# Attention scores of a two-layer kernel: one plain fp32 product per head instead of three fp32r products

## The chip, the cores and the metric

The kernel runs on one core of one Trainium2 chip. The metric is the device time of one execution in microseconds (us). A profiled execution gives the trace from which all rows below are taken.

## The reference, cut to what matters

Two layers, each with a cross attention and a feed-forward block, on x of 8 batches x 128 tokens x 256 channels and a context of 8 x 128 x 128. Each attention has 16 heads of width 128:

```python
x = x + xattn(layernorm(x), ctx, ...)     # layer 0
x = x + ffn_28_experts_top6(layernorm(x), ...)
x = x + xattn(layernorm(x), ctx, ...)     # layer 1
x = x + ffn_7_experts_top2(layernorm(x), ...)

# xattn
q = rmsnorm((h @ Wq).reshape(B, Sq, H, D), gq)
k = rmsnorm((c @ Wk).reshape(B, Skv, H, D), gk)
v = (c @ Wv).reshape(B, Skv, H, D)
scores = einsum('bqhd,bkhd->bhqk', q, k) / sqrt(D)
out = einsum('bhqk,bkhd->bqhd', softmax(scores), v)
return out.reshape(B, Sq, H * D) @ Wo
```

All inputs are fp32. The expert choice of the feed-forward blocks hangs on the attention's result.

## The kernel before, in words

Everything lives in on-chip memory: `R` is one large buffer of type fp32r, `F` one of fp32, both cut into overlapping regions by hand. fp32r is the type that TensorE reads with reduced precision. To keep fp32 accuracy, nearly every product is made as three fp32r products (`mm3`, lines 242 to 246): an operand is split into a high part (its value rounded to fp32r) and a low part (the rest), and high x high (line 244), high x low (245) and low x high (246) are summed in PSUM. The high part is a copy with a type change, the low part a subtraction. The routed experts of layer 0 use plain fp32 products instead (lines 1071 and 1088).

An attention layer is a pipeline over 32 units: 8 batches x 4 groups of 4 heads. Each engine has its own program, written out by hand in one order (`at_pe`, `at_act`, `at_dve`, `at_pool`); engines wait for each other by semaphores that count units. In step t the stages work on different units: Q and K products on unit t, squares (SQ) on t-1, transposes of q and k (TR) on t-2, scores (SC) on t-3, transposes of the probabilities (PT) on t-4, the product with the context (PC) on t-5, the output product (OUT) on t-6. So a layer has 3 steps in which the pipeline fills before the first scores, and 6 in which it drains.

TensorE's order in one step: scores of four heads (12 products of 128x128, line 513), transposes of q (521) and k (526), in some steps a transpose of the layernorm of another batch (358 or 981), output products (544, twelve of 128x256), the product with the context (554, three of 128x512), the transposes of the probabilities (562), Q (578, six of 128x512) and K (588, three of 128x512).

Around the scores:
- TensorE transposes q and k of a unit into two PSUM banks, after waiting until the split of the unit before is done (lines 519 and 524).
- ScalarE copies the turned q out as `qTH` (line 609). VectorE makes `kTH` with the gains multiplied in (706), `qTL` (708) and `kTL` (710). All four are buffered once; ScalarE and VectorE wait for the scores of the unit before (`s_done`).
- TensorE's scores wait for `qT_l` and `kT_l`, and until the exponentials of the unit before have read the scores' bank (lines 509 to 511).
- VectorE takes the maximum of the scores (685), GpSimd multiplies it by the scale of q (782), ScalarE makes the exponentials with their sums (617, four a unit), VectorE their reciprocal (723), GpSimd the division (807).
- In the same step VectorE also sums the squares (696, 698, 700), splits the turned probabilities (740) and the context product (728), and GpSimd makes the power -1/2 (788) and scales k (790). At the start of a batch GpSimd copies the context (255), VectorE subtracts (661 and 665), ScalarE copies the layernorm's parts (598, 599); in some steps of layer 1 VectorE adds up the experts' results and makes the next layernorm (946 to 990).
- While the pipeline fills, VectorE also splits weights (438, 452) between its steps.

Of the kernel before, what the change touches and what calls it, by code (L numbers as in the profile page):

```python
# [12 lines left out]
F32R = mybir.dt.float32r  # L13
BF16 = mybir.dt.bfloat16
U32 = mybir.dt.uint32
ALU = mybir.AluOpType
# [3 lines left out]
P = 128  # L20
# [5 lines left out]
HG = 4  # L26
# [22 lines left out]
def wait(eng, sem, count):  # L49

    if isinstance(count, int) and count <= 0:
        return
    eng.wait_ge(sem, count)


def f(ap):

    return ap.bitcast(FP32)


def program(nc, d):
    ctx = ExitStack()
    with ctx:
        def sb(name, shape, dt=FP32):
            return ctx.enter_context(nc.sbuf_tensor(name + "_sb", shape, dt))
# [4 lines left out]
        def sems(prefix, names):  # L70

            return {n: sem(f"{prefix}_{n}") for n in names.split()}
# [4 lines left out]
        ctxN = sb("ctxN", [P, TILES, P])  # L77
        ident = sb("ident", [P, P])
        small = sb("small", [P, 1328])
        R = sb("R", [P, 29696], F32R)  # L80
        F = sb("F", [P, 15280])
        ps = ctx.enter_context(nc.psum_tensor("ps", [P, 8, 512], FP32))
        xs_d = nc.dram_tensor("xs", (TILES * P, XROW), FP32, kind="Internal").ap()
        yt_d = nc.dram_tensor("yt", (TOP0 * TOK, DIM), FP32, kind="Internal").ap()
# [29 lines left out]
        for L in range(2):  # L114
# [9 lines left out]
            for g_ in range(NG):  # L124
                for wk, wv in ((WkH[L], wvH[L]), (WkL[L], wvL[L])):
# [5 lines left out]
        ctH, ctL, cnH, cnL = (m.take(P) for _ in range(4))  # L131
        pTH, pTL, pcH, pcL = (m.take(HG, P) for _ in range(4))
        qk_r = m.at
        qTH, qTL, kTH, kTL = (m.take(HG, P) for _ in range(4))

        m = Cut(R, tail_r)
        hotP = [m.take(TOP0, P) for _ in range(2)]
# [23 lines left out]
        probs = [w.take(HG, P) for _ in range(2)]  # L161
        q_sq, k_sq = w.take(HG, P), w.take(HG, P)
        xn_one = w.take(DIM)
        w = Cut(F, slot_at[1])
        first = [w.take(DIM) for _ in range(4)]
        wv_raw = [w.take(HEADS, P), Cut(F, HEADS * DIM).take(HEADS, P)]
# [17 lines left out]
        w = Cut(F)  # L184
# [42 lines left out]
        ident_ready, const_ready, gqk_ready = sem("ident_ready"), sem("const_ready"), sem("gqk_ready")  # L227
        stored = sem("stored")
        LN = sems("ln", "bn mv eps rstd xn tr h l")
        U = sems("at", "q_done k_done q_sq k_sq red eps rms k_sc qT_tr kT_tr qT_h qT_l kT_h kT_l s_done nmax nbias p_exp rinv "  # L230
                 "p_norm pT_tr pT_h pT_l pc_done pc_h pc_l o_done x_s ct_h ct_l cn_h cn_l x_add")
        AT = [{**U, **sems(f"at{k}", "wqk_in0 wqk_in1 wvo_in0 wvo_in1 wvo_h wvo_l mh ml m_mm wqk_h wq_l wk_l")} for k in range(2)]
        AT[0]["wvo_l2"] = sem("at0_wvo_l2")
# [8 lines left out]
        def mm3(pe, out, lH, lL, rH, rL, start, stop):  # L242

            nc.tensor.matmul(out, lH, rH, start=start, stop=False, skip_group_check=True)  # L244
            nc.tensor.matmul(out, lH, rL, start=False, stop=False, skip_group_check=True)  # L245
            return nc.tensor.matmul(out, lL, rH, start=False, stop=stop, skip_group_check=True)  # L246
# [125 lines left out]
        def heads(bank):  # L372
            return ps[:, bank, :].rearrange("p (h n) -> p h n", h=HG)
# [126 lines left out]
        def at_pe(L, after):  # L500
            S, eng = AT[L], nc.tensor

            def step(t, b, g_):
                if b == 0:
                    wait(eng, S["ml"], (0, 0, 4, 8)[g_])
                u = unit(L, t, g_, SC)
                if u:
                    n = u[0]
                    eng.wait_ge(S["qT_l"], n + 1)
                    eng.wait_ge(S["kT_l"], n + 1)  # L510
                    wait(eng, S["p_exp"], n)
                    for i in range(HG):
                        last = mm3(eng, heads(SB)[:, i, :], qTH[:, i, :], qTL[:, i, :], kTH[:, i, :], kTL[:, i, :], True, True)
                    last.then_inc(S["s_done"], 1)
                u = unit(L, t, g_, TR)
                if u:
                    n, ug, par = u
                    eng.wait_ge(S["q_sq"], n + 1)
                    wait(eng, S["qT_l"], n)
                    for i in range(HG):  # L520
                        last = nc.tensor.transpose(heads(QTB)[:, i, :], q_tok[par][:, i, :], ident[:])  # L521
                    last.then_inc(S["qT_tr"], 1)
                    eng.wait_ge(S["k_sc"], n + 1)
                    wait(eng, S["kT_l"], n)
                    for i in range(HG):
                        last = nc.tensor.transpose(heads(KTB)[:, i, :], k_tok[par][:, i, :], ident[:])  # L526
                    last.then_inc(S["kT_tr"], 1)
                w_ = whole(b, g_, 3)
                if w_ is not None and b < TILES:
                    eng.wait_ge(S["k_sq"], t + L * UNITS)  # L530
                    ln1_turn(L + 1, w_)
                t2 = ahead(L, t, 0)
                if t2 is not None:
                    eng.wait_ge(S["k_sq"], t + L * UNITS)
                    ln2_turn(t2)
                u = unit(L, t, g_, OUT)
                if u:
                    n, ug, par = u
                    eng.wait_ge(S["pc_l"], n + 1)
                    if ug == 0:  # L540
                        wait(eng, S["x_add"], L * TILES + b + (g_ - OUT) // NG)
                    for i in range(HG):
                        hd = ug * HG + i
                        last = mm3(eng, ps[:, AB, 0:DIM], pcH[:, i, :], pcL[:, i, :], MH[L][:, hd, :], ML[L][:, hd, :],
                                   hd == 0, hd == HEADS - 1)
                    last.then_inc(S["o_done"], 1)
                u = unit(L, t, g_, PC)
                if u:
                    n, ug, par = u
                    eng.wait_ge(S["pT_l"], n + 1)  # L550
                    wait(eng, S["pc_l"], n)
                    if ug == 0:
                        eng.wait_ge(S["cn_l"], L * TILES + b + (g_ - PC) // NG + 1)
                    mm3(eng, ps[:, PCB, :], cnH, cnL, pTH.rearrange("p h n -> p (h n)"),
                        pTL.rearrange("p h n -> p (h n)"), True, True).then_inc(S["pc_done"], 1)
                u = unit(L, t, g_, PT)
                if u:
                    n, ug, par = u
                    eng.wait_ge(S["p_norm"], n + 1)
                    wait(eng, S["pT_l"], n)  # L560
                    for i in range(HG):
                        last = nc.tensor.transpose(heads(PTB)[:, i, :], probs[par][:, i, :], ident[:])  # L562
                    last.then_inc(S["pT_tr"], 1)
                if whole(b, g_, 3) == TILES - 2:
                    eng.wait_ge(S["k_sq"], (L + 1) * UNITS)
                    ln1_turn(L + 1, TILES - 2)
                u = unit(L, t, g_, 0)
                if u:
                    n = u[0]
                    if b == 0:  # L570
                        eng.wait_ge(S["wq_l"], g_ + 1)
                        eng.wait_ge(S["wk_l"], g_ + 1)
                    if g_ == 0:
                        eng.wait_ge(S["x_s"], L * TILES + b + 1)
                        eng.wait_ge(S["ct_l"], L * TILES + b + 1)
                    wait(eng, S["q_sq"], n)
                    for ch in range(CH):
                        last = mm3(eng, ps[:, QB, :], xsH[L][:, ch, :], xsL[L][:, ch, :], WqH[L][g_][:, ch, :], WqL[L][g_][:, ch, :],
                                   ch == 0, ch == CH - 1)
                    last.then_inc(S["q_done"], 1)  # L580
                    wait(eng, S["k_sq"], n)
                    w_ = whole(b, g_, 3)
                    if w_ is not None:
                        eng.wait_ge(LN["l"], (L + 1) * TILES + w_ + 1)
                    t2 = ahead(L, t, 0)
                    if t2 is not None:
                        eng.wait_ge(L2["l"], t2 + 1)
                    mm3(eng, ps[:, KB, :], ctH, ctL, WkH[L][g_], WkL[L][g_], True, True).then_inc(S["k_done"], 1)
            at_steps(eng, step, after)

        def at_act(L, after):
# [9 lines left out]
            def step(t, b, g_):  # L601
# [3 lines left out]
                if u:  # L605
                    n = u[0]
                    eng.wait_ge(S["qT_tr"], n + 1)
                    wait(eng, S["s_done"], n)
                    nc.scalar.copy(qTH, heads(QTB)).then_inc(S["qT_h"], 1)
                u = unit(L, t, g_, SC)  # L610
                if u:
                    n, ug, par = u
# [43 lines left out]
        def at_dve(L, after):  # L656
# [10 lines left out]
            def step(t, b, g_):  # L667
# [34 lines left out]
                if u:  # L702
                    n = u[0]
                    eng.wait_ge(S["kT_tr"], n + 1)
                    wait(eng, S["s_done"], n)
                    nc.vector.tensor_scalar(kTH, heads(KTB), gqk[:, L:L + 1], None, ALU.mult).then_inc(S["kT_h"], 1)  # L706
                    eng.wait_ge(S["qT_h"], n + 1)
                    nc.vector.tensor_tensor(qTL, heads(QTB), f(qTH), ALU.subtract).then_inc(S["qT_l"], 1)
                    eng.wait_ge(S["kT_h"], n + 1)
                    nc.vector.scalar_tensor_tensor(kTL, heads(KTB), gqk[:, L:L + 1], f(kTH), ALU.mult,  # L710
                                                   ALU.subtract).then_inc(S["kT_l"], 1)
                w_ = whole(b, g_, 3)
                if w_ is not None:
                    ln1_low(L + 1, w_)
# [1100 lines left out]
```

## Time and profile before

| | us |
|---|---|
| runs shown | 993.87, 995.80, 1434.49 |
| their median | 995.8 |
| profiled execution | 991.34 |
| its span | 989.6 |
| TensorE busy (products) | 858.4 |
| VectorE busy | 674.8 |
| ScalarE busy | 578.2 |
| GpSimd busy | 542.5 |

In the profile PE is TensorE's products, PEld its weight loads, which overlap products, DVE VectorE, ACT ScalarE, POOL GpSimd; L513 is line 513 of the kernel. A row of a timeline has the start, the duration, the engine, the line, the operation with its output and input, a count, and in brackets the engine's idle time before it and what ended that. A product's duration is longer than the step to the next one, as products are pipelined: the step is read from two starts. The products of `mm3` all stand at lines 244 to 246, whoever calls it.

### The profile page before, as it was taken

The numbers are of one execution on the slowest core, as the hardware profiler recorded it, in microseconds if no ns is written. First come the engines' busy times: TensorE is split into PE (matmuls) and PEld (weight loads), VectorE is DVE, ScalarE is ACT, GpSimd is POOL, SyncE is SP. The second block draws the span as 40 slices with busy tenths as digits, with TensorE's granted clock in tenths as the row PEclk, the third lists the DMA queues.
The fourth block names the chain that finished last, engine by engine and source line by source line (L and its number), as shares of the span: only waits on it lengthen the run. The fifth ranks groups of instructions, "written<-read, shape, count | busy, mean of one in ns | idle before, by whom it ended". The sixth has DMA issues, their size and how long they took to land.

```text
span 989.6 us, 18176 instructions
## 1 busy us (share of the span) xinstructions
PE 858.4 (87%) x5086; PEld 716.4 (72%) x5086; DVE 674.8 (68%) x1459; ACT 578.2 (58%) x1462; POOL 542.5 (55%) x579
## 2 busy tenths in 40 slices
PE   4799999999826888888878847999999998899997
PEld 3689999998724555555555636888888987788886
DVE  6989888988474343433323368899999984776765
ACT  4888888887324333333323347887888873555552
POOL 4765665656102666556556456767666655546440
PEclk9999999999855999999999979999999999899999
DMA  9220000000011444554450041111001001101001
GB/s 315 83 72 7 2 5 7 6 7 6 6 32 51 143 130 146 152 163 140 156 195 13 2 128 33 33 34 32 1 1 65 2 1 33 33 33 64 32 0 42
DMA packets 38923, 59.62 MB, mean 60 GB/s; under 512 B 7718, under 2 KB 28204, under 8 KB 38832
## 3 DMA queue, kind: packets, MB, share of 16 engines
q1 hardware_dynamic: 31631, 45.23, 14.4%
q0 software_dynamic: 7200, 13.31, 4.3%
q8 instruction: 41, 0.67, 0.3%
q14 instruction: 51, 0.41, 0.1%
HBM read 78.79 MB, written 12.04 MB: 92 GB/s over the span
## 4 chain that ended last, share of the span: by engine, by line
PE 72%; DVE 13%; issue 7%; ACT 4%; DMA 3%; SPq 1%; POOL 1%; DVEq 0%; POOLq 0%; ACTq 0%
PE ps L244 15%; PE ps L246 15%; PE ps L245 15%; PE ps L1071 10%; PE ps L1088 6%; PE ps L562 2%; PE ps L521 2%; PE ps L526 2%; PE ps L1079 2%; PE ps L1058 2%; DMA F_sb<-wo 1%; DVE R_sb L397 1%; DVE R_sb L706 1%; DVE R_sb L710 1%; ACT R_sb L1113 1%
## 5 line engine op out<-in xcount | busy, mean ns | idle before, releaser
L244 PE MATMUL ps<-R_sb 128*128 128x256 f32 (+3 forms) x1064 | 356.1, 335 | 29.7 <-DVE R_sb L728 5.0
L246 PE MATMUL ps<-R_sb 128*128 128x256 f32 (+3 forms) x1064 | 344.5, 324 | 0.0
L245 PE MATMUL ps<-R_sb 128*128 128x256 f32 (+3 forms) x1064 | 344.2, 324 | 0.0
L244 PEld LDWEIGHTS ps<-R_sb 128*128 128x128 f32 (+1 forms) x1064 | 205.4, 193 | 53.8 <-issue 16.3
L246 PEld LDWEIGHTS ps<-R_sb 128*128 128x128 f32 (+1 forms) x1064 | 205.0, 193 | 17.1
L245 PEld LDWEIGHTS ps<-R_sb 128*128 128x128 f32 (+1 forms) x1064 | 205.7, 193 | 12.9
L788 POOL TENSOR_TENSOR small_sb<-small_sb 128x8 f32<-128x8 f32 x64 | 105.4, 1647 | 80.9 <-DVE small_sb L700 80.7
L1071 PE MATMUL ps<-F_sb 128*128 (+1 forms) x300 | 113.1, 501 | 32.2 <-issue 26.7
L921 POOL DMA_INDIRECT F_sb<-xs,x_row_sb x75 | 77.0, 1027 | 97.2 <-DVE y_row_sb L1265 32.1
L617 ACT ACTIVATE F_sb<-ps,small_sb 128x128 f32<-128x128 f32 x256 | 114.3, 461 | 16.1 <-POOL small_sb L782 15.1
L1071 PEld LDWEIGHTS ps<-F_sb 128*128 128x128 f32 x300 | 52.6, 195 | 68.0 <-issue 52.9
L931 POOL DMA_INDIRECT yt<-F_sb,y_row_sb x75 | 76.1, 1015 | 42.4 <-issue 27.8
L1273 DVE TENSOR_TENSOR F_sb<-ps,F_sb 128x176 f32<-128x176 f32 x75 | 25.6, 341 | 105.6 <-ACT F_sb L1129 105.6
L1129 ACT ACTIVATE F_sb<-ps 128x176 f32<-128x176 f32 x75 | 23.8, 317 | 119.7 <-PE ps L1071 119.7
L1088 PE MATMUL ps<-F_sb 88*128 (+1 forms) x300 | 78.4, 383 | 8.1 <-DVE F_sb L1278 8.1
L807 POOL TENSOR_TENSOR F_sb<-F_sb,small_sb 128x512 f32<-128x512 f32 x64 | 67.1, 1049 | 7.4 <-DVE small_sb L723 7.4
L790 POOL TENSOR_TENSOR F_sb<-F_sb,small_sb 128x512 f32<-128x512 f32 x64 | 67.6, 1056 | 5.0
L685 DVE TENSOR_REDUCE small_sb<-ps 128x4 f32<-128x512 f32 x64 | 44.0, 687 | 31.6 <-PE ps L246 23.5
L1135 ACT ACTIVATE F_sb<-ps,small_sb 128x256 f32<-128x256 f32 x75 | 35.6, 474 | 47.3 <-PE ps L1088 47.3
L1278 DVE COPY F_sb<-ps 88x256 f32<-88x256 f32 x75 | 31.5, 420 | 46.3 <-PE ps L1079 45.7
L255 POOL TENSOR_TENSOR R_sb<-F_sb,small_sb 128x512 fp32r<-128x512 f32 x24 | 32.2, 1342 | 55.9 <-PE ps L246 38.7
L644 ACT COPY F_sb<-ps 128x512 f32<-128x512 f32 x64 | 37.7, 590 | 42.5 <-PE ps L246 42.5
(216 smaller groups left out, 1687.9 us busy)
## 6 DMA issues: line engine op xcount, KB each, us to landing
F_sb<-gu SPq DMA_DIRECT2D x75, 352.0 KB
F_sb<-wd SPq DMA_DIRECT2D x75, 176.0 KB
F_sb<-w SPq DMA_DIRECT2D x8, 770.0 KB, 4.3
F_sb<-yt SPq DMA_DIRECT2D x8, 768.0 KB, 4.6
F_sb<-wo SPq DMA_DIRECT2D x4, 1024.0 KB, 9.2
F_sb<-wvT SPq DMA_DIRECT2D x4, 512.0 KB, 6.9
F_sb<-wq SPq DMA_DIRECT2D x4, 512.0 KB, 8.2
F_sb<-wq SPq DMA_DIRECT2D x2, 1024.0 KB, 7.7
```

What stands on the lines that cost most here:

```text
L244: nc.tensor.matmul(out, lH, rH, start=start, stop=False, skip_group_check=True)
L245: nc.tensor.matmul(out, lH, rL, start=False, stop=False, skip_group_check=True)
L246: return nc.tensor.matmul(out, lL, rH, start=False, stop=stop, skip_group_check=True)
L617: last = nc.scalar.activation(probs[par][:, i, :], heads(SB)[:, i, :], ACT.Exp, bias=nbias[:, ug, i:i + 1], scale=rms[:, ug, i:i + 1], acc ...
L685: nc.vector.tensor_reduce(nmax[:, ug, :], heads(SB), AX.X, ALU.max, negate=True).then_inc(S["nmax"], 1)
L788: nc.gpsimd.tensor_tensor(rms[:, ug, :], ms[:, ug, :], m_half, ALU.pow).then_inc(S["rms"], 1)
L790: nc.gpsimd.tensor_tensor(k_tok[par], k_tok[par], per_head(rms[:, ug, HG:2 * HG]), ALU.mult).then_inc(S["k_sc"], 1)
L807: nc.gpsimd.tensor_tensor(probs[par], probs[par], per_head(rinv[:, ug, :]), ALU.mult).then_inc(S["p_norm"], 1)
L921: eng.indirect_dma_start(out=x_slot[s_ % XB], out_offset=None, in_=xs_d[:, :], in_offset=bass.IndirectOffsetOnAxis(ap=x_row[:, s_:s_ + 1], ...
L931: eng.indirect_dma_start(out=yt_d[:, :], out_offset=bass.IndirectOffsetOnAxis(ap=y_row[:, s_:s_ + 1], axis=0), in_=y_f[s_ % YBUF], in_offs ...
L1071: last = nc.tensor.matmul(ps[:, G0B[s_ % 2], 0:PAIR], xT_f[s_ % 2][:, ch, :], wide, start=ch == 0, stop=ch == CH - 1, skip_group_check=True)
L1088: last = nc.tensor.matmul(ps[:, Y0B[s_ % 2], 0:DIM], hT_f[s_ % 2][0:HALFM, c_, :], wide, start=c_ == 0, stop=c_ == 1, skip_group_check=True)
```

## The change

The scores become one plain fp32 product per head. `qT` and `kT` take the place of the four high and low parts; they are fp32 and lie in `F` behind the other scratch of the attention, and `R` shrinks by as much as the parts above them need less. VectorE's two subtractions (708 and 710) go; its multiplication by the gains (706) and ScalarE's copy (609) stay and write fp32. The semaphores `qT_h`, `qT_l`, `kT_h`, `kT_l` become `qT_cp` and `kT_cp`, signalled by these two.

```diff
-        R = sb("R", [P, 29696], F32R)
-        F = sb("F", [P, 15280])
+        R = sb("R", [P, 28160], F32R)
+        F = sb("F", [P, 15872])
...
-        qTH, qTL, kTH, kTL = (m.take(HG, P) for _ in range(4))
...
+        qT, kT = w.take(HG, P), w.take(HG, P)
...
-                    eng.wait_ge(S["qT_l"], n + 1)
-                    eng.wait_ge(S["kT_l"], n + 1)
+                    eng.wait_ge(S["qT_cp"], n + 1)
+                    eng.wait_ge(S["kT_cp"], n + 1)
                     wait(eng, S["p_exp"], n)
                     for i in range(HG):
-                        last = mm3(eng, heads(SB)[:, i, :], qTH[:, i, :], qTL[:, i, :], kTH[:, i, :], kTL[:, i, :], True, True)
+                        last = nc.tensor.matmul(heads(SB)[:, i, :], qT[:, i, :], kT[:, i, :], start=True, stop=True,
+                                                skip_group_check=True)
                     last.then_inc(S["s_done"], 1)
...
-                    wait(eng, S["qT_l"], n)
+                    wait(eng, S["qT_cp"], n)
...
-                    wait(eng, S["kT_l"], n)
+                    wait(eng, S["kT_cp"], n)
...
-                    nc.scalar.copy(qTH, heads(QTB)).then_inc(S["qT_h"], 1)
+                    nc.scalar.copy(qT, heads(QTB)).then_inc(S["qT_cp"], 1)
...
-                    nc.vector.tensor_scalar(kTH, heads(KTB), gqk[:, L:L + 1], None, ALU.mult).then_inc(S["kT_h"], 1)
-                    eng.wait_ge(S["qT_h"], n + 1)
-                    nc.vector.tensor_tensor(qTL, heads(QTB), f(qTH), ALU.subtract).then_inc(S["qT_l"], 1)
-                    eng.wait_ge(S["kT_h"], n + 1)
-                    nc.vector.scalar_tensor_tensor(kTL, heads(KTB), gqk[:, L:L + 1], f(kTH), ALU.mult,
-                                                   ALU.subtract).then_inc(S["kT_l"], 1)
+                    nc.vector.tensor_scalar(kT, heads(KTB), gqk[:, L:L + 1], None, ALU.mult).then_inc(S["kT_cp"], 1)
```

## Rows read from the trace of the kernel before

**Rows 1.** Page: busy us and share by engine; chain that ended last, by engine.

```profile
PE 858.4 (87%) x5086; PEld 716.4 (72%) x5086; DVE 674.8 (68%) x1459; ACT 578.2 (58%) x1462; POOL 542.5 (55%) x579
...
PE 72%; DVE 13%; issue 7%; ACT 4%; DMA 3%; SPq 1%; POOL 1%; DVEq 0%; POOLq 0%; ACTq 0%
```

**Rows 2.** Busy time by stretch: length, PE, PEld, DVE, ACT, POOL, clock, DMA.

```profile
60.00:240.00 180.00, 180.00 (x1270) 164.98 (x1270) 157.96 (x310) 150.43 (x411) 109.82 (x124) 1.00 0.02 6
625.00:800.00 175.00, 173.54 (x1204) 155.88 (x1204) 162.70 (x335) 142.56 (x396) 114.00 (x126) 1.00 0.07 24
```

**Rows 3.** Timeline of TensorE, one steady unit of layer 0.

```profile
128.14 0.22 PE L244 MATMUL ps<-R_sb 128*128 128x128 f32 x1
128.20 0.27 PE L245 MATMUL ps<-R_sb 128*128 128x128 f32 x1
...
129.32 0.28 PE L246 MATMUL ps<-R_sb 128*128 128x128 f32 x1
129.43 0.62 PE L521 MATMUL ps<-ident_sb,F_sb 128*128 128x128 f32 x4
...
130.45 0.28 PE L245 MATMUL ps<-R_sb 128*128 128x256 f32 x1
130.57 0.28 PE L246 MATMUL ps<-R_sb 128*128 128x256 f32 x1
...
134.98 0.22 PE L244 MATMUL ps<-R_sb 128*128 128x128 f32 x1
```

**Rows 4.** Timeline of TensorE, the router's products of layer 0 (28 columns).

```profile
253.94 0.26 PE L246 MATMUL ps<-routers_sb,R_sb 128*128 128x28 f32 x1
254.05 0.26 PE L244 MATMUL ps<-routers_sb,R_sb 128*128 128x28 f32 x1
```

**Rows 5.** Timeline of TensorE, plain fp32 products of one expert slot, 352 columns.

```profile
318.63 1.45 PE L1071 MATMUL ps<-F_sb 128*128 x4 [0.46 <-issue]
...
319.02 0.76 PE L1071 MATMUL ps<-F_sb 128*128 x2
...
319.32 0.76 PE L1071 MATMUL ps<-F_sb 128*128 x2
...
319.32 0.19 PEld L1071 LDWEIGHTS ps<-F_sb 128*128 128x128 f32 x1
```

**Rows 6.** Groups by line and shape: VectorE's three operations on turned q and k.

```profile
L706 DVE TENSOR_SCALAR R_sb<-ps,small_sb 128x512 fp32r<-128x512 f32 x64 | 48.0, 750 | 0.0
L710 DVE SCALAR_TENSOR_TENSOR R_sb<-ps,small_sb,R_sb 128x512 fp32r<-128x512 f32 x64 | 47.5, 742 | 0.0
...
L708 DVE TENSOR_TENSOR R_sb<-ps,R_sb 128x512 fp32r<-128x512 f32 x64 | 43.5, 680 | 0.2 <-ACT R_sb L609 0.2
```

**Rows 7.** Timeline of TensorE, the fills of layer 0 and of layer 1.

```profile
47.65 0.30 PE L244 MATMUL ps<-R_sb 128*128 128x128 f32 x1 [1.17 <-DVE R_sb L710]
...
53.57 0.30 PE L244 MATMUL ps<-R_sb 128*128 128x128 f32 x1 [0.98 <-DVE R_sb L708]
...
608.46 0.30 PE L244 MATMUL ps<-R_sb 128*128 128x128 f32 x1 [1.59 <-DVE R_sb L710]
...
621.27 0.48 PE L244 MATMUL ps<-R_sb 128*128 128x512 f32 x1 [1.30 <-DVE R_sb L990]
```

**Rows 8.** Timeline of TensorE, the last two score groups of layer 0.

```profile
244.03 0.30 PE L244 MATMUL ps<-R_sb 128*128 128x128 f32 x1 [0.68 <-issue]
...
249.29 0.30 PE L244 MATMUL ps<-R_sb 128*128 128x128 f32 x1 [0.28 <-ACT F_sb L617]
```

**Rows 9.** Timeline of ScalarE in the unit of rows 3.

```profile
132.66 0.59 ACT L632 CAST R_sb<-ps 128x512 fp32r<-128x512 f32 x1
...
134.49 0.59 ACT L644 COPY F_sb<-ps 128x512 f32<-128x512 f32 x1 [0.75 <-PE ps L246]
...
136.93 0.59 ACT L609 CAST R_sb<-ps 128x512 fp32r<-128x512 f32 x1 [0.38 <-PE ps L521]
137.49 0.46 ACT L617 ACTIVATE F_sb<-ps,small_sb 128x128 f32<-128x128 f32 x1
```

More of the change, by code:

```diff
@@ L229, in program @@
         LN = sems("ln", "bn mv eps rstd xn tr h l")
-        U = sems("at", "q_done k_done q_sq k_sq red eps rms k_sc qT_tr kT_tr qT_h qT_l kT_h kT_l s_done nmax nbias p_exp rinv "
+        U = sems("at", "q_done k_done q_sq k_sq red eps rms k_sc qT_tr kT_tr qT_cp kT_cp s_done nmax nbias p_exp rinv "
                  "p_norm pT_tr pT_h pT_l pc_done pc_h pc_l o_done x_s ct_h ct_l cn_h cn_l x_add")
```

## The prediction

> **What bounds the kernel now.** I read four views, from the coarse to the fine. First the page's busy shares and its chain of waits [rows 1]: TensorE is busy 87% of the span and carries 72% of the chain, VectorE 13%. That is a mean over stages with different limits, so the second view cuts out the two attention stages in their steady part, the only stages the diff touches [rows 2]. From 60 to 240 us (layer 0) TensorE is busy 180.00 of 180.00 us; from 625 to 800 us (layer 1) 173.54 of 175.00. VectorE follows with 158 and 163 us, ScalarE with 150 and 143. The granted clock is 1.00, the 2.4 GHz level, in both. So in the steady part any time that TensorE gives back is time of the span, until another engine's loop becomes longer.
>
> The third view is TensorE's timeline through one unit of four heads [rows 3]. The unit begins with its scores at 128.14 us and the next unit's scores begin at 134.98: 6.84 us a unit. The twelve fp32r score products start at 128.14 to 129.32 and the transposes at 129.43, so the scores hold TensorE for 1.29 us. Starts are 0.11 us apart, though the first two are only 0.06 apart. The 128x256 products of the same unit are 0.12 us apart. In the fourth view, the timeline of the router's products [rows 4], the moving operand is only 28 columns wide and the starts are still 0.11 us apart. A price that is the same for 28 and for 128 columns is not the price of streaming columns: what recurs with each product at 0.11 us is its own weight load.
>
> **The change on TensorE.** Removed: 12 fp32r products in each unit. Added: 4 plain fp32 products. The trace shows plain fp32 products in the routed experts [rows 5]: two 352-column products of line 1071 give four records (x4), so one fp32 product is two records, each with its weight load. The records start at 319.02 and 319.32, 0.30 us apart: two passes of 352 columns at 2.4 GHz make 2 x 352 / 2.4 = 293 ns, and a few ns are left over. The next weight load starts at 319.32 together with a product, so load and stream run side by side. A fp32 product is four passes in two records.
>
> At 128 columns a record streams 2 x 128 / 2.4 = 107 ns, and its weight load recurs at 111 ns [rows 4]. If the two overlap as in rows 5, a record costs between 0.111 (weight load alone) and 0.120 us (the fp32r 128x256 row, which streams as long, 107 ns, beside the same load). I take 0.115. A unit's scores then take 8 x 0.115 = 0.92 us against 12 x 0.111 = 1.33: 0.41 us less; the ends are 0.45 and 0.37. If load and stream did not overlap, a record would cost 0.111 + 0.107 = 0.218 and a unit 0.41 us more; that is the far end.
>
> The Trainium skill ("FP8 and Floating Point Precision", TensorE Precision Notes) says that true FP32 takes four passes through the array, and reduced fp32 reads a truncated operand once. Counted in passes alone the change goes from three to four and the scores would cost a third more; rows 5 agree on the four, rows 4 say that the three are not paid by the pass.
>
> **The change on the other engines.** VectorE loses lines 708 and 710: 680 and 742 ns, 64 of each, 91 us of busy time in all [rows 6]. Line 706 stays, with a plain fp32 result; it reads PSUM as before, so I leave it at 750 ns, with 0.59 us as the lower end, what ScalarE takes for the same shape [rows 9]. ScalarE's copy stays: with an fp32r result it takes 0.59 us (line 609), with an fp32 one 0.59 (line 644) [rows 9], no difference. Nothing is added to any queue: no DMA is touched, and no instruction moves past another. The scores wait for two semaphores as before, each signalled one or two VectorE instructions earlier; behind that wait stand TensorE's transposes and everything later in its order. Buffers move within on-chip memory, at no time.
>
> In the steady part VectorE's 1.42 us a unit lies beside TensorE's work and is worth nothing by itself. It counts where TensorE waits for it. At the fills TensorE stood 1.17 us for line 710 and 0.98 for line 708 in layer 0, 1.59 and 0.98 for the same two and 1.30 for line 990 in layer 1 [rows 7]; the second 0.98 repeats the first, of which the row stands. Together 6.0 us. Not all of it goes. Once 708 and 710 are gone, VectorE's line 661 waits for GpSimd's copy of the context at the start of a batch, and in layer 1 ScalarE loads its table before the first exponential; I take two thirds, 4.0 us (ends 2 and 6). At the drains the score groups stood 0.68 and 0.28 us in layer 0 [rows 8], and the same pair again in layer 1: 1.9 us, of which I take 1.5. In the steady part of layer 1 TensorE stood 1.46 us in all [rows 2], behind a VectorE that was busy 93%; I take 1.0.
>
> **Whether TensorE stays the bound.** With 0.41 us less, a unit would take 6.43 us. VectorE goes from 6.0 us a unit (158 of 180 us at 6.84) to 4.6. ScalarE is next: 5.7 us by its busy time. Its records overlap, so its own timeline is closer [rows 9]: from line 632 at 132.66 to line 617 at 137.49 it stood 0.75 us for the Q product and 0.38 for the transposes. The exponentials follow the scores through line 685 and a GpSimd product, so when scores end 0.41 earlier they start earlier by as much, or by 0.38 where the wait before line 609 runs out first. The 0.75 before line 644 is left to absorb that, so ScalarE does not reach TensorE. In the step that opens a batch ScalarE has two more copies, and there the wait at 632 may vanish, but the one at 644 is still there.
>
> **Sum.** Of the 64 score groups, 59 have TensorE at work without a wait for data behind them (30 in layer 0, from 53.57 on, 29 in layer 1, from 622 on). 59 x 0.41 = 24.2; fills 4.0; drains 1.5; steady waits 1.0: 30.7 us. The profiled execution took 991.34 us (span 989.6, with 1.7 around it): 991.3 - 30.7 = 960.6. The two near runs shown are 993.87 and 995.80, the median 995.8, 0.45% above the profiled one; on that scale it is 965. I forecast 963, between the two.
>
> **Rivals.**
> *Paid by the pass (slower).* If the 0.111 us were the price of one pass rather than of a weight load, or load and stream came in series, a fp32 product of four passes costs 0.444 against 0.333 us: 4 x 0.111 = 0.44 us more a unit. 59 x 0.44 = 26 more, less the 4 to 6.5 at fills and drains: 991.3 + 20 = 1011. It decides from a record spacing of 1.33 / 8 = 0.167 us. For it: rows 3 show no 128-column product cheaper than 0.11 but the first pair. Against: the 28-column rows, and rows 5. The Trainium skill's page named above, taken by passes alone, has the same sign. Chance 0.03.
> *No gain on TensorE (same).* A record costs some 0.16 us because weight loads of 128-column fp32 records are not fully covered: 12 x 0.111 - 8 x 0.16 = 0.05, 3 us, and 6.5 from VectorE: 982. For it: no 128-column fp32 product is in the trace. Against: the gaps of rows 5 leave only a few ns. Chance 0.06.
> *Another loop takes over (about 2%).* The round from scores over line 685, the exponentials and the copies back to the Q product becomes the longest, and a unit gives back only 0.2 us: 59 x 0.2 + 6.5 = 18 less, 973. For it: ScalarE and VectorE stand at 80 to 93% in rows 2. Against: the 0.75 and 0.38 of rows 9. Chance 0.11.
>
> **How the numbers follow.** The forecast has 0.80. Its own ends: 0.45 a unit with all waits gone, 59 x 0.45 + 9.4 = 36, 955; 0.37 with the lower ends, 22 + 4 = 26, 965, or 970 on the median's scale. The range 951 to 983 takes in the second and third rivals and leaves out the slower one and some of the edges. Faster by over 2% (some 20 us, about what a measurement of this kernel can tell from no change) holds the forecast and a third of the third rival, 0.84; within 2% the rest of it and the second, 0.13; slower 0.03.
>
> **What would show it.** Right: the new score line has 512 records, about 0.115 us apart; lines 244 to 246 go from 1064 to 808 each; the scores' stretch is 0.9 and a steady unit 6.4 us; TensorE is still busy all of the steady part; VectorE's busy time is 90 us lower, ScalarE's unchanged; the waits for 708 and 710 are gone, and at the batch's first Q product a wait for line 661 stands in their place. Wrong: records 0.16 us or more apart, or TensorE idle between steady units, with ScalarE's lines 617 or 644 named as the releaser.

## The result, and the profile after

The changed kernel took 971.86 us (median; 970.34 to 973.62), the one before 995.76: a ratio of 0.977 [0.974, 0.979]. One of the four executions of the kernel before took 1434.49 us; it stands in the median and not in the ratio. Two later measurements gave 0.973 [0.970, 0.976] and 0.971 [0.968, 0.974]. So the gain is 24 to 27 us by the medians; 963 had been forecast. The profiled execution of the changed kernel took 972.63 us, with a span of 970.9: 18.7 less than the one before, where the sum had promised 30.7. Most of this document is about those 12 us.

In the kernel after, the scores stand at line 513, the transposes of q and k at 522 and 527, those of the probabilities at 563; ScalarE's copy of the turned q is 610, the exponentials 618, VectorE's multiplication by the gains 707 (706 before). The page's busy shares, its chain by engine and two of its groups, which answer to [rows 1] and [rows 6]:

```profile
PE 837.6 (86%) x4830; PEld 694.7 (72%) x4830; DVE 601.8 (62%) x1331; ACT 572.5 (59%) x1462; POOL 543.6 (56%) x579
...
PE 63%; DVE 12%; issue 9%; POOL 7%; ACT 5%; DMA 3%; SPq 1%; DVEq 0%; POOLq 0%; ACTq 0%
...
L244 PE MATMUL ps<-R_sb 128*128 128x256 f32 (+1 forms) x808 | 289.2, 358 | 21.2 <-DVE R_sb L724 5.0
...
L513 PE MATMUL ps<-F_sb 128*128 128x128 f32 x512 | 68.0, 276 | 4.1 <-ACT F_sb L618 4.1
```

512 new records, two for each of 256 products, and 808 calls of line 244 where there were 1064: the change does what it says. VectorE is 73 us less busy, not 90: the two subtractions overlapped their neighbours in the pipeline, so their 91 us by durations were fewer in the engine's time. What stayed on the other engines kept its price, by the groups by line and shape:

```profile
L707 DVE TENSOR_SCALAR F_sb<-ps,small_sb 128x512 f32<-128x512 f32 x64 | 48.0, 750 | 0.0
...
L610 ACT COPY F_sb<-ps 128x512 f32<-128x512 f32 x64 | 38.4, 601 | 1.8 <-PE ps L522 1.8
```

TensorE's timeline through one steady unit, against [rows 3]:

```profile
121.48 1.05 PE L513 MATMUL ps<-F_sb 128*128 128x128 f32 x8
122.36 0.60 PE L522 MATMUL ps<-ident_sb,F_sb 128*128 128x128 f32 x4
122.80 0.60 PE L527 MATMUL ps<-ident_sb,F_sb 128*128 128x128 f32 x4
...
127.90 1.05 PE L513 MATMUL ps<-F_sb 128*128 128x128 f32 x8
```

From the first start of the scores to that of the transposes it is 0.88 us, eight records at 0.110 (1.29 before); the next unit's scores begin 6.42 us after these (6.84 before). The 0.42 us a unit is the forecast's 0.41. Busy time by stretch, against [rows 2] (the first stretch now reaches into the drain, since the stage ends earlier):

```profile
60.00:240.00 180.00, 178.01 (x1227) 161.55 (x1226) 137.18 (x273) 153.96 (x432) 114.59 (x130) 1.00 0.02 6
612.00:790.00 178.00, 174.36 (x1195) 157.44 (x1194) 144.19 (x303) 150.39 (x424) 122.17 (x136) 1.00 0.07 23
```

TensorE still fills layer 0's steady part. In layer 1 it stood 3.64 us of 178, where it had stood 1.46 of 175: the wait that was to go has grown.

To see where the 12 us are, I cut both timelines at the same instructions: the start of the q transposes of units 0 and 4, the start of the last scores, VectorE's last addition to x. "Forecast" deals the sum of the prediction out to the same pieces (0.41 for each of the score groups that lies in a piece, and the waits).

| piece | before | after | gain | forecast |
|---|---|---|---|---|
| up to layer 0's transposes of unit 0 | 34.76 | 34.65 | 0.1 | 0 |
| layer 0: fill, to those of unit 4 | 25.85 | 23.05 | 2.8 | 2.2 |
| layer 0: to the last scores | 188.68 | 178.22 | 10.5 | 11.8 |
| layer 0: to the last addition to x | 21.50 | 19.86 | 1.6 | 0.4 |
| experts, to layer 1's transposes of unit 0 | 324.57 | 329.14 | -4.6 | 0 |
| layer 1: fill | 27.98 | 26.24 | 1.7 | 3.0 |
| layer 1: to the last scores | 193.63 | 184.17 | 9.5 | 12.8 |
| layer 1: to the last addition to x | 18.36 | 19.90 | -1.5 | 0.4 |
| to the end | 154.27 | 155.67 | -1.4 | 0 |
| sum | 989.6 | 970.9 | 18.7 | 30.7 |

Half of what is missing is lost in code that the change does not touch. Most of the rest is in the two pieces "to the last scores" and in layer 1's fill, and there the timeline names it; layer 1's last piece but one (-1.5) is a matter of the clock and comes in the account of the prediction.

**The fills.** The waits for 708 and 710 [rows 7] are gone. Some of TensorE's waits in both fills now (that for line 786 was there before, behind line 790, with 1.84 and 1.31 us):

```profile
37.09 0.66 PE L527 MATMUL ps<-ident_sb,F_sb 128*128 128x128 f32 x4 [1.84 <-POOL F_sb L786]
...
56.73 1.13 PE L513 MATMUL ps<-F_sb 128*128 128x128 f32 x8 [0.36 <-ACT F_sb L618]
...
597.64 1.13 PE L513 MATMUL ps<-F_sb 128*128 128x128 f32 x8 [1.43 <-ACT F_sb L618]
...
605.99 0.41 PE L977 MATMUL ps<-ident_sb,F_sb 128*128 128x128 f32 x2 [1.11 <-DVE F_sb L966]
...
609.49 0.47 PE L244 MATMUL ps<-R_sb 128*128 128x512 f32 x1 [0.57 <-DVE R_sb L986]
```

Not line 661 at the batch's first Q, as the prediction had it, is late next, but the exponentials (618) and, in layer 1, the next layernorm (966, 986).

**The drain.** Of the waits of [rows 8] the 0.68 is gone and the 0.28 has become 1.16, in both layers. TensorE, VectorE, ScalarE and GpSimd of the kernel after, at the end of layer 0:

```profile
235.92 1.13 PE L513 MATMUL ps<-F_sb 128*128 128x128 f32 x8 [1.16 <-ACT F_sb L618]
...
231.87 1.11 DVE L666 TENSOR_TENSOR R_sb<-ctxN_sb,R_sb 128x128 fp32r<-128x128 f32 x1 [0.40 <-POOL R_sb L255]
232.91 0.68 DVE L686 TENSOR_REDUCE small_sb<-ps 128x4 f32<-128x512 f32 x1
...
233.91 0.46 ACT L618 ACTIVATE F_sb<-ps,small_sb 128x128 f32<-128x128 f32 x1 [1.99 <-POOL small_sb L778]
...
231.44 0.40 POOL L255 TENSOR_TENSOR R_sb<-ctxN_sb,small_sb 128x128 fp32r<-128x128 f32 x1
231.80 1.04 POOL L803 TENSOR_TENSOR F_sb<-F_sb,small_sb 128x512 f32<-128x512 f32 x1
233.66 0.21 POOL L778 TENSOR_TENSOR small_sb<-small_sb 128x4 f32<-128x4 f32 x1 [0.83 <-DVE small_sb L686]
```

Read backwards: the last scores wait until the exponentials of the group before have read the bank; these wait for GpSimd's product with the maximum (778), that for VectorE's maximum (686), and the maximum stands in VectorE's order behind line 666, the low part of the next context, which waits for GpSimd's copy (255). VectorE comes to line 666 earlier than before, GpSimd's copy does not, and nothing is left in between that hides it: VectorE now stands 0.40 us for the copy. The 1.11 us of line 666 itself are not new; before, line 665 took 1.11 us at 245.25, right behind the work ahead of it. Up to the last scores, TensorE's waits at the two drains were 1.9 us and are 2.8 now: twice 1.16, and twice 0.24 for line 786 a little earlier.

**The steps of layer 1 with a layernorm in them.** TensorE's waits in the steady part of layer 1 (what it waited for, us in all, times, the longest), before from 625 to 800 us, then after from 612 to 790:

```profile
PE ps L358 <- DVE F_sb L351: 1.5, 4, 0.4
...
PE ps L977 <- DVE F_sb L966: 1.9, 5, 0.4
PE ps L358 <- DVE F_sb L351: 1.8, 4, 0.5
```

The four at line 358 were there before, the five at 977 are new. Ahead of these five stands the same line 666; VectorE, TensorE and GpSimd:

```profile
630.25 1.11 DVE L666 TENSOR_TENSOR R_sb<-ctxN_sb,R_sb 128x128 fp32r<-128x128 f32 x1 [0.93 <-POOL R_sb L255]
631.29 0.40 DVE L966 TENSOR_SCALAR F_sb<-x_sb,small_sb 128x256 f32<-128x256 f32 x1
...
631.83 0.41 PE L977 MATMUL ps<-ident_sb,F_sb 128*128 128x128 f32 x2 [0.38 <-DVE F_sb L966]
...
629.80 0.41 POOL L255 TENSOR_TENSOR R_sb<-ctxN_sb,small_sb 128x128 fp32r<-128x128 f32 x1
630.16 1.06 POOL L803 TENSOR_TENSOR F_sb<-F_sb,small_sb 128x512 f32<-128x512 f32 x1
```

From the transposes of one unit to those of the next, a plain step of layer 1 went from 6.84 to 6.42, but the nine steps that carry a part of the next layernorm went from 7.30 to 7.19 (five) and from 7.72 to 7.27 (four): 5 x 0.11 + 4 x 0.45 = 2.4 us, where 9 x 0.41 and the 1.0 of waits had been counted, 4.7.

### The profile page after: what moved, and what is told of

Its sections match the earlier page's. It is cut to its first block, busy times and chain, and to the rows that moved or that the text cites. A ratio compares the mean times of both kernels' runs of the same rounds, so it can differ in the third digit from the quotient of the medians.

```text
span 970.9 us, 17536 instructions
## 1 busy us (share of the span) xinstructions
PE 837.6 (86%) x4830; PEld 694.7 (72%) x4830; DVE 601.8 (62%) x1331; ACT 572.5 (59%) x1462; POOL 543.6 (56%) x579
## 4 chain that ended last, share of the span: by engine, by line
PE 63%; DVE 12%; issue 9%; POOL 7%; ACT 5%; DMA 3%; SPq 1%; DVEq 0%; POOLq 0%; ACTq 0%
PE ps L244 11%; PE ps L246 11%; PE ps L245 11%; PE ps L1067 10%; PE ps L1084 7%; PE ps L513 4%; POOL small_sb L784 3%; PE ps L563 2%; PE ps L1075 2%; PE ps L527 2%; PE ps L1054 2%; PE ps L522 1%; ACT F_sb L618 1%; DVE small_sb L699 1%; DVE small_sb L697 1%
## 5 line engine op out<-in xcount | busy, mean ns | idle before, releaser
L244 PE MATMUL ps<-R_sb 128*128 128x256 f32 (+1 forms) x808 | 289.2, 358 | 21.2 <-DVE R_sb L724 5.0
L246 PE MATMUL ps<-R_sb 128*128 128x256 f32 (+1 forms) x808 | 276.2, 342 | 0.0
L245 PE MATMUL ps<-R_sb 128*128 128x256 f32 (+1 forms) x808 | 276.2, 342 | 0.0
L244 PEld LDWEIGHTS ps<-R_sb 128*128 128x128 f32 x808 | 157.9, 195 | 38.1 <-issue 11.5
L246 PEld LDWEIGHTS ps<-R_sb 128*128 128x128 f32 x808 | 157.5, 195 | 17.1
L245 PEld LDWEIGHTS ps<-R_sb 128*128 128x128 f32 x808 | 158.3, 196 | 11.0
L1067 PEld LDWEIGHTS ps<-F_sb 128*128 128x128 f32 x300 | 53.6, 199 | 69.3 <-issue 54.5
L513 PEld LDWEIGHTS ps<-F_sb 128*128 128x128 f32 x512 | 66.6, 192 | 10.8 <-issue 6.1
L513 PE MATMUL ps<-F_sb 128*128 128x128 f32 x512 | 68.0, 276 | 4.1 <-ACT F_sb L618 4.1
L1084 PEld LDWEIGHTS ps<-F_sb 88*128 88x128 f32 x300 | 52.1, 194 | 14.0 <-issue 9.7
```

The source lines that it names most:

```text
L513: last = nc.tensor.matmul(heads(SB)[:, i, :], qT[:, i, :], kT[:, i, :], start=True, stop=True, skip_group_check=True)
L1067: last = nc.tensor.matmul(ps[:, G0B[s_ % 2], 0:PAIR], xT_f[s_ % 2][:, ch, :], wide, start=ch == 0, stop=ch == CH - 1, skip_group_check=True)
L1084: last = nc.tensor.matmul(ps[:, Y0B[s_ % 2], 0:DIM], hT_f[s_ % 2][0:HALFM, c_, :], wide, start=c_ == 0, stop=c_ == 1, skip_group_check=True)
```

## The experiments

The expectations use letters. Theory A: the fp32 products on TensorE are the gain, each unit is 0.42 us shorter, and what is missing lies in waits of layer 1 and the drains and in stages that vary by themselves. B: the change itself lengthens the experts' stage. C: VectorE's relief is the gain. D: a record is paid by the columns that its passes stream. E: ScalarE's round is the next limit, close below. G and H are about line 666: G, its place in VectorE's order costs the new kernel what is missing in the attention; H, moving it is worth the same in the kernel before. F: the wait that this move removes at the drains is covered by what follows. I: moving GpSimd's power only makes its next power late.

**The two kernels again, on one chip** (no edit).

> The kernel before once more, unaltered, for a second trace. Theory A (the experts' stages vary by themselves): the routed experts' stage (first to last line 1071), 250.4 us in the first trace, comes out longer, 251 to 256 us, and the span with it; the attention of layer 0 (first score group to line 1035) and the steady unit of 6.84 us repeat within 0.5%. Rival B (the change makes the experts longer): 250 to 251 us again.

> The changed kernel once more, unaltered, for a second trace and more times. Theory A (the attention gives 26 us in the first pair of traces, and the experts' stages, 4.4 and 2.9 us longer there, vary by themselves with the granted clock): time 968 to 974, ratio to before 0.974 to 0.980, and the routed experts' stage (first to last line 1067) of another length than 255 us by 1 us or more. Rival B (the change itself makes the experts' stages longer): that stage is again 254 to 256 us, and 250 to 251 in the kernel before.

Before: 992.87 us in its one execution. After: 969.64, 0.973 [0.970, 0.976]. The attention repeats to a few hundredths: from the transposes of unit 4 to those of unit 31 it is 184.78 and 189.72 us in both traces of before, 172.99 and 178.95 in one of after, 172.97 and 178.96 in the other. The experts do not repeat: from the first to the last product of that stage 250.6 and 253.7 us before, 255.0 and 252.5 after, at a granted clock of 0.96 or 0.97. A third trace of after (below) has 253.4, and the other experiments lie between 251.1 and 255.7 in whichever form. So A holds against B for most of it: the first trace of before had the shortest stage of all, and its 3.1 us below the second are most of the 4.6. The whole piece of the table from layer 0's last addition to layer 1's first transposes took 327.86 us before and 326.61 after in this second pair, so there it was not the longer one. Whether a microsecond of the rest belongs to the change, these few traces don't separate.

**VectorE's two subtractions kept, beside the fp32 products.** They write a scratch that nobody reads, and the scores wait for them.

```diff
+                    eng.wait_ge(S["qT_cp"], n + 1)
+                    nc.vector.tensor_tensor(spare, heads(QTB), qT, ALU.subtract).then_inc(S["qT_l"], 1)
+                    eng.wait_ge(S["kT_cp"], n + 1)
+                    nc.vector.scalar_tensor_tensor(spare2, heads(KTB), gqk[:, L:L + 1], kT, ALU.mult,
+                                                   ALU.subtract).then_inc(S["kT_l"], 1)
```

> Plain fp32 scores, but VectorE's two subtractions are still made (into a scratch that nobody reads) and the scores wait for them as before. Theory A (TensorE's products are the gain): steady unit 6.42 us as in the changed kernel, fills and drains as before; 2 to 5 us above the changed kernel, 974 to 978. Rival C (VectorE's relief is the gain, TensorE's time beside it): unit 6.8 us and 990 or more.

977.79 us, 0.981 [0.977, 0.985]. TensorE's timeline (the scores are line 514 here):

```profile
123.60 1.05 PE L514 MATMUL ps<-F_sb 128*128 128x128 f32 x8
124.49 0.60 PE L523 MATMUL ps<-ident_sb,F_sb 128*128 128x128 f32 x4
...
130.02 1.05 PE L514 MATMUL ps<-F_sb 128*128 128x128 f32 x8
```

The unit is 6.42 us. Of the 26 us of the whole change in the same measurement (0.973), the products alone give 18 or 19 (0.981). They stay 8 us above the kernel after, where 2 to 5 had been expected: fills and drains are not all that VectorE's relief is worth beside the shorter unit. TensorE's waits in the steady part of layer 1, from 617 to 795 us:

```profile
PE ps L359 <- DVE F_sb L352: 3.3, 4, 0.8
PE ps L983 <- DVE F_sb L972: 1.9, 5, 0.4
```

**The three fp32r products kept, the subtractions gone.** One zero tile, written once, takes the place of both low parts; so the low parts are left out of the scores.

```diff
-                        last = nc.tensor.matmul(heads(SB)[:, i, :], qT[:, i, :], kT[:, i, :], start=True, stop=True,
-                                                skip_group_check=True)
+                        last = mm3(eng, heads(SB)[:, i, :], qT[:, i, :], zT[:, i, :], kT[:, i, :], zT[:, i, :], True, True)
```

> Three fp32r products per head as before, but the low parts are a buffer of zeros written once, and VectorE's two subtractions are gone: the low parts' share of the scores is left out. Theory A: steady unit 6.84 us as in the kernel before, a gain only at fills and drains, 3 to 6 us below before, 990 to 993. Rival C (VectorE's relief is the gain): unit 6.5 us or less and 975 to 980.

991.81 us, 0.997 [0.994, 0.999]. The q transposes of two units that follow each other:

```profile
128.96 0.62 PE L523 MATMUL ps<-ident_sb,F_sb 128*128 128x128 f32 x4
...
135.80 0.62 PE L523 MATMUL ps<-ident_sb,F_sb 128*128 128x128 f32 x4
```

6.84 us a unit again. VectorE's relief alone is worth 3 or 4 us; C falls. The two parts by themselves make 19 + 3.5 = 22.5 of the 26: a rest that these intervals hardly separate from nothing.

Two things show only when these two runs are laid side by side. First, the steady part of layer 1: TensorE waits 1.5 us there before, nothing with VectorE's relief alone (623 to 797 us), 5.2 with the products alone, 3.6 with both. So the relief takes out 1.5 us either way, and the shorter unit puts in 3.6: TensorE comes to the layernorm's transposes before the layernorm is there. Second, the drains: with the relief alone the last scores wait 1.15 us in both layers; with the products alone two groups wait, 0.70 and 0.68. So most of the 1.16 of the kernel after comes with VectorE's relief: the wait for line 710 went, and the next one behind it, on GpSimd's order, took its place.

**Half of the columns.** Each score product reads only 64 columns of k; the right half of the scores is left out.

```diff
-                        last = nc.tensor.matmul(heads(SB)[:, i, :], qT[:, i, :], kT[:, i, :], start=True, stop=True,
+                        last = nc.tensor.matmul(heads(SB)[:, i, 0:P // 2], qT[:, i, :], kT[:, i, 0:P // 2], start=True, stop=True,
```

> The changed kernel, but each score product streams 64 columns of k instead of 128: the right half of the scores is left out (old values of the bank stand there). A record's stream falls from 107 to 53 ns, its weight load stays. Theory A (a record costs its weight load, 0.11 us): eight records still take 0.88 us and the steady unit stays 6.42. Rival D (a record costs its passes, which at 128 columns happen to be 0.107 us): eight records take 0.45 to 0.50 us and the unit falls to 6.0.

972.89 us in its one execution. TensorE's timeline:

```profile
121.04 1.00 PE L513 MATMUL ps<-F_sb 128*128 128x64 f32 x8
121.87 0.61 PE L522 MATMUL ps<-ident_sb,F_sb 128*128 128x128 f32 x4
...
127.40 1.00 PE L513 MATMUL ps<-F_sb 128*128 128x64 f32 x8
```

Eight records take 0.83 us instead of 0.88: with half of the columns a record goes from 0.110 to 0.104, not to half, and the unit from 6.42 to 6.36. D falls. What a record of this width costs is nearly all a fixed part. That this part is its weight load fits [rows 4] and was not shown by itself: in no run does a product go without a load.

**One fp32r product per head.** `qT` and `kT` become fp32r, and the low parts are left out of the scores. This asks how much further TensorE can give back.

```diff
-        qT, kT = w.take(HG, P), w.take(HG, P)
...
+        qT, zT, kT = (m.take(HG, P) for _ in range(3))
```

> One fp32r product per head instead of a plain fp32 one: the low parts' share of the scores is left out, and VectorE's two subtractions with it. Four weight loads a unit instead of eight. Theory A (one load, 0.11 us, for each record; TensorE still the bound at 6.42): scores 0.44 us, unit 5.98, another 20 to 26 us below the changed kernel, about 948. Rival E (ScalarE's round is the bound close below 6.42): unit 6.2 us or more, TensorE idle between units, 958 or more.

959.47 us, 0.962 [0.960, 0.963]. TensorE's timeline, and its waits from 600 to 775 us (what it waited for, us in all, times, the longest):

```profile
124.80 0.56 PE L513 MATMUL ps<-R_sb 128*128 128x128 f32 x4
125.20 0.62 PE L522 MATMUL ps<-ident_sb,F_sb 128*128 128x128 f32 x4
...
130.75 0.56 PE L513 MATMUL ps<-R_sb 128*128 128x128 f32 x4
```

```profile
PE ps L358 <- DVE F_sb L351: 7.0, 6, 1.6
PE ps L977 <- DVE F_sb L966: 4.9, 5, 1.6
```

A plain unit is 5.95 us, another 0.47 less, and TensorE still fills it. By units alone that would be 60 x 0.47 = 28 us; 10 came, for the layernorm's steps now wait 12 us in layer 1. E was half right: there is a next limit, but it is VectorE's and GpSimd's order around the layernorm, not ScalarE's round.

**Line 666 moved behind the maximum of the next step,** in the kernel after; the same edit in the kernel before is the fourth.

```diff
+                u = unit(L, t - 1, (t - 1) % NG, PC) if t else None
+                if u and u[1] == NG - 1 and (t - 1) // NG <= TILES:
+                    cn_low((t - 1) // NG - 1)
...
-                u = unit(L, t, g_, PC)
-                if u and u[1] == NG - 1 and b <= TILES:
-                    cn_low(b - 1)
```

> The changed kernel with VectorE's line 666 (low part of the context, which waits for GpSimd) moved from the end of a step behind line 686 of the next step, so that the maximum of the scores does not stand behind it. Theory A (in the drains the last score group waits 1.16 us for exponentials that are late because of this order): that wait is gone in both layers, 2 to 3 us below the changed kernel. Rival F (the wait is covered by what follows in the drain): the wait goes and the time stays within 0.5 us.

964.74 us, 0.968 [0.966, 0.970]. VectorE and GpSimd in the step shown above, and TensorE's waits from 600 to 790 us (first rows):

```profile
624.62 0.41 DVE L966 TENSOR_SCALAR F_sb<-x_sb,small_sb 128x256 f32<-128x256 f32 x1 [0.63 <-POOL small_sb L961]
625.28 0.69 DVE L686 TENSOR_REDUCE small_sb<-ps 128x4 f32<-128x512 f32 x1 [0.25 <-PE ps L513]
625.89 0.28 DVE L666 TENSOR_TENSOR R_sb<-ctxN_sb,R_sb 128x128 fp32r<-128x128 f32 x1
...
624.83 1.11 POOL L803 TENSOR_TENSOR F_sb<-F_sb,small_sb 128x512 f32<-128x512 f32 x1
```

```profile
PE ps L358 <- DVE F_sb L351: 1.2, 4, 0.3
PE ps L977 <- DVE F_sb L966: 1.1, 1, 1.1
```

The five steps of 7.19 fall to 6.63, the four of 7.27 to 7.13, and layer 1 from the transposes of unit 3 to those of unit 31 from 186.70 to 183.43 us: 3.3 us, about what 5 x 0.56 + 4 x 0.14 says. So line 666 was what held the five. Of the four it was not: at line 358 TensorE still waits 1.2 us of 1.8. At the drains the 1.16 fell to 0.34 in both layers, so the order was the cause there too. As the time had moved by more than all that, it was run again beside the kernel after:

> The changed kernel again, on the chip of the next three, as the measure for them: 968 to 973, ratio to before 0.971 to 0.978.

> The changed kernel with line 666 behind line 686, again, beside the changed kernel. Theory G (a wait that the change laid bare: VectorE stands for GpSimd's copy of the context, the layernorm and with it TensorE behind it): some 5 us below the changed kernel, as the first run's 961.5 us span let see. Rival A (2 to 3 us at the drains, the rest of the first run's gain an accident of the clock): 2 to 3 us below.

968.54 and 967.49 us, both 0.971 [0.967, 0.974]. In the trace the stage repeats (186.71 against 183.31), in the time the two are 1 us apart, within the interval of either. The gain of 5 us seen at first is not confirmed. A good part of it was the clock, at least in the profiled executions: from 243 to 257 us, behind layer 0's router products, the granted clock was 1.00 in the first trace of this edit and 0.77 in the second, and from the last scores of layer 0 to its last addition to x they took 18.3 and 21.5 us. G's cause is right for the five steps and the drains; its price is 3 us in layer 1's steps, about what this measurement can tell from nothing. F can't be told from A by these times.

> The kernel before (three fp32r products, both subtractions) with the same move, line 665 behind line 685. Theory G (the wait is one that the shorter step laid bare; before, VectorE came to line 665 after GpSimd was done): within 2 us of the kernel before, steps of layer 1 as before. Rival H (the order was as bad before, and the move is worth as much there): 5 us or more below before.

In the kernel before: 993.93 us, 0.998 [0.995, 1.000]. The five steps of 7.30 fall to 7.05, the four of 7.72 stay: 1.3 us. The wait was there already, a quarter of a microsecond a time, under a longer unit. By the trace H falls, 1.3 us against 3.3; the times, 2 us here and 1 us there, do not separate the two.

**GpSimd's power for the layernorm moved up as well,** right behind its product with the maximum (778), together with the edit above.

```diff
+                w_ = whole(b, g_, 2)
+                if w_ is not None:
+                    ln1_rstd(L + 1, w_)
+                t2 = ahead(L, t, 1)
+                if t2 is not None:
+                    ln2_rstd(t2)
```

> The changed kernel with line 666 behind 686, and with GpSimd's power -1/2 of the layernorms moved ahead of the powers and the scaling of k in its order, into a stretch in which GpSimd is idle. Theory G (what is left of TensorE's waits in the steady part of layer 1 is lines 351 and 966, which stand for that power): these waits go, another 1 to 3 us below the version with line 666 moved alone. Rival I (the next power of GpSimd is late by as much, and the transposes of k wait): no gain or up to 2 us above it.

967.68 us, 0.971 [0.968, 0.975]. Layer 0's last long step goes from 7.02 to 6.63 and layer 1's stretch to 182.61, but the four steps of 7.13 go to 7.24 to 7.35, TensorE's waits at line 358 come to 1.8 us again, and the time is that of the kernel after. That is nearer to I than to G. No version here that keeps the whole of the scores beats the kernel after for certain.

## Why the prediction was right, and where not

The time lies in the range, but it does not tell the forecast from its nearest rival: 971.86 is closer to the 973 of "another loop takes over" than to 963. The traces do: a plain unit is 6.42 us and TensorE fills it. Of the 30.7 us of the sum, 24 to 27 came by the medians.

- **The price of a record** was taken as 0.115 us, between 0.111 and 0.120; it is 0.110, and with 64 columns 0.104, so hardly a matter of columns. The step held, and with it the unit: 6.43 forecast, 6.42 measured. The rival "paid by the pass" needed 0.167. The Trainium skill ("FP8 and Floating Point Precision", TensorE Precision Notes) counts four passes for true FP32; the four agree with the two-record rows [rows 5], but four heads went from 1.29 to 0.88 us, so passes alone gave the wrong sign here.
- **VectorE and ScalarE**: the operations that stayed cost 750 and 601 ns with fp32 results, as taken. VectorE's relief is worth nothing in plain steps: without the subtractions but with the old products the unit stayed 6.84.
- **The fills** were put at 4.0 us beside their score groups. With the groups' 1.2 that makes 5.2, and 4.5 came. The size held, the successor named did not: exponentials and layernorm are late next, not line 661.
- **The drains**, 1.5 us, were mis-sized. One wait of 0.68 went, another grew from 0.28 to 1.16 in each layer. With the 0.24 at line 786 TensorE stands 0.9 us longer there than before instead of 1.5 less. The step took both waits to go with VectorE's subtractions; it overlooked that VectorE's order has line 666 ahead of the maximum, and that 666 waits for GpSimd. Moving 666 behind the maximum brought the 1.16 to 0.34.
- **The steady waits of layer 1**, 1.0 us, have the wrong sign: TensorE stood 3.6 us there instead of 1.5. VectorE's relief by itself did what the step says: without the subtractions but with the old products the 1.5 are gone. What the sum had wrong is to count this and the full 0.41 for the nine steps with a layernorm: there the shorter unit runs into 3.6 us of new waits, and the steps gave 2.4 us instead of 4.7. This is the third rival in small. The prediction looked for it on ScalarE and found the slack that is indeed still there. For the five steps that line 666 holds, moving it shows the cause. For the other four it stays open. Ahead of line 351 they have VectorE's line 945, which takes 1.15 us there while GpSimd's line 803 is under way, and 0.43 where it is not (618.0); no run moved it.
- **The stages left alone** were taken as equal in both executions. They were 6 us longer (-4.6 and -1.4). The repeats show that the experts' stage varies by 3 us between executions of one kernel (by 5 over all traces, at granted clocks of 0.95 to 0.97); so a forecast on one execution's own scale carries a few microseconds of chance.
- **The ends of the attention** differ by the clock. Busy time by stretch (length, PE, PEld, DVE, ACT, POOL, granted clock, DMA) some 8 us behind the last scores, of the kernel before in layers 0 and 1 and of the kernel after in the same:

```profile
257.00:261.00 4.00, 4.00 (x20) 4.00 (x20) 0.00 (x0) 0.00 (x0) 0.00 (x0) 0.50 0.10 35
...
825.00:829.00 4.00, 3.12 (x24) 2.71 (x23) 0.42 (x1) 0.84 (x3) 4.00 (x5) 1.00 0.00 0
```

```profile
244.00:248.00 4.00, 4.00 (x20) 3.67 (x20) 0.00 (x0) 0.00 (x0) 0.00 (x0) 0.57 0.09 33
...
803.00:807.00 4.00, 4.00 (x22) 3.60 (x22) 0.16 (x1) 0.00 (x0) 4.00 (x7) 0.63 0.00 0
```

In layer 1 the same output products ran at 1.00, the 2.4 GHz level, before, and at 0.63, mostly the 1.2 GHz level, after; in layer 0 the low stretch was longer before. That is the -1.5 and the larger part of the +1.6 of the table. The +1.6 is chance: in the second pair of traces this piece of layer 0 took 19.9 us in both kernels. In each case TensorE had just run a row of router products (28 or 8 columns each) at a clock of 1.00 or just below. Why the clock fell behind them in layer 1 after and not before, in both traces of each, was not tried and stays open.

## What to carry to other kernels

Before products are counted by passes, look for a narrow product in the trace: where 28, 64 and 128 columns cost nearly the same, what counts is the number of records, each with a weight load, and one fp32 product (two) beats three fp32r ones (three). When the bounding engine's loop gets shorter, go through the irregular steps too (a batch's first, those with a layernorm, the last two): there the bounding engine may run into a helper's wait that the longer loop had hidden, and the same microsecond is then counted twice in a sum. Before a few microseconds are put down to a change, run the old kernel twice and see which stages repeat.

## What the runs showed of the hardware

- VectorE's line 666 takes 1.11 us when GpSimd's line 803 is under way and 0.28 us when that is just about to end (625.89, against 624.83 + 1.11) or when GpSimd does nothing (563.60 in the kernel after): in the slow case both end within 0.15 us of each other. So the later one looks held until the earlier is done. The Trainium skill ("SBUF — State Buffer", SBUF: two separate sides) says that VectorE and GpSimd share one port pair, which a VectorE operation with two operands in SBUF and a GpSimd operation that reads SBUF take in turn, each for its whole instruction; the trace agrees, 1.11 against 0.28.
- Four fp32r products of 128x128 took 0.40 us, eight fp32 records 0.88, eight of 64 columns 0.83: 0.10 to 0.11 us each, whichever of the two types and whichever of these widths.
